# Matmuls of ones ahead of TensorE's waits in a decoder layer

### Which function is being tuned?

```
x = x + attn(layernorm(x))        # "t" and "c" below
x = x + wkv(w, u, layernorm(x), ctx)   # "d": a recurrence along the sequence
x = x + ffn(layernorm(x))         # 8 routed experts, 2 per token, and 2 shared experts

# attn
hh = time_shift(h)
k, v, r = [(h * m + hh * (1 - m)) @ W.T for m, W in ((mk, Wk), (mv, Wv), (mr, Wr))]
x = x + sigmoid(r) * (recurrence of k, v) @ Wo.T
kk = mix(layernorm(x)) @ Wkey.T
x = x + sigmoid(mix_r @ Wcr.T) * (silu(kk) @ Wval.T)

# ffn, experts of width 640
topk_w, topk_i = top_k(sigmoid(logits), 2)
out = sum over chosen e of topk_w[e] * (silu(x @ wg[e].T) * (x @ wu[e].T)) @ wd[e]
out = out + the same with both shared experts, unweighted
```

### What was edited?

A helper issues a given number of matmuls whose stationary operand is a 128x128 f16 tile of ones and whose moving operand is a column of it, repeated to the width of the PSUM place (512 columns, in down 256). They write, with start and stop set, into the place that the step's own first matmul then overwrites. Where needed, the wait for the place is put ahead of them and the wait for the step's input behind them. Their numbers by step and item stand in WARM: 26, 8 and 11 in t_turn, 6 and 7 in t_k, 9 in t_v, 3 and 2 in t_o, 14 in e_g0 and 10, 8 and 10 in the first three downs.

```diff
+WARM = dict(t_turn={0: 26, 1: 8, 3: 11}, t_k={0: 6, 1: 7}, t_v={3: 9}, t_o={0: 3, 1: 2}, e_g0={6: 14}, down={0: 10, 1: 8, 2: 10})
...
+            def keep_clock(ps, user, i):
+                for _ in range(WARM.get(user, {}).get(i, 0)):
+                    pe.matmul(ps, ones[:], ones[:, 0:1].to_broadcast([P, ps.shape[-1]]), start=True, stop=True)
+
...
             def t_turn(i):
+                after(pe, S["t_x1"], i)
+                keep_clock(pF, "t_turn", i)
                 pe.wait_ge(S["t_hn"], i + 1)
-                after(pe, S["t_x1"], i)
                 turn(pF, lambda n, c: F["hn"][:, n, c * P:(c + 1) * P], S["t_turned"])
...
                     pe.wait_ge(S["weights_in"][0], 16)
+                    ps = take_bank("t_" + n, i, evicted, i + 1)
+                    keep_clock(ps, "t_" + n, i)
                     pe.wait_ge(S["t_mix" + n], i + 1)
-                    project(take_bank("t_" + n, i, evicted, i + 1), w, F["mix" + n], S["t_" + n], range(HC))
+                    project(ps, w, F["mix" + n], S["t_" + n], range(HC))
...
             def t_o(i):
+                keep_clock(pF, "t_o", i)
                 pe.wait_ge(S["t_gated"], i + 1)
...
             def shared_part(ps, p, i, column, ready):
+                if ready is S["e_g"] and p == 0:
+                    keep_clock(ps, "e_g0", i)
                 pe.wait_ge(S["shared_x"][i % 2], 32 * (i // 2 + 1))
...
             def down(b, k, w):
-                pe.wait_ge(S["b_hT"][k], 16 * (b // 2 + 1) if isinstance(b, int) else 8 * (b - k) + 16)
                 if not isinstance(b, int) or b > 1:
                     pe.wait_ge(S["b_y"], b - 1)
+                if isinstance(b, int):
+                    keep_clock(pY[k], "down", b)
+                pe.wait_ge(S["b_hT"][k], 16 * (b // 2 + 1) if isinstance(b, int) else 8 * (b - k) + 16)
```

### What does the profiler show before the change?

The page is one execution under the profiler, slowest core; times in us unless marked ns, Lnnn a source line. Parts: engine busy times, 40 slices in busy tenths (PEclk is TensorE's granted clock), DMA queues, the critical chain, the costliest instruction groups (busy, mean ns, idle before and its releaser), DMA issues. The chain is left out here.

```text
span 656.5 us, 12646 instructions
## 1 busy us (share of the span) xinstructions
PE 580.3 (88%) x3815; PEld 455.0 (69%) x3815; DVE 421.8 (64%) x821; ACT 379.2 (58%) x646; POOL 179.8 (27%) x257
## 2 busy tenths in 40 slices
PE   1599878899999999999989697978998999999881
PEld 0477667788888888888978576845665666665551
DVE  3553685989789788868898698633544455444440
ACT  4687978988778877885884655321232233333220
POOL 3212333421452116310242012201222233222232
PEclk9989987999999999999999988998999999999995
DMA  6999622352254434284669979549777878877772
GB/s 223 399 411 348 256 90 33 123 140 89 83 169 137 148 99 143 99 309 153 156 223 305 343 230 330 181 96 179 101 110 109 116 112 122 117 117 115 111 112 27
DMA packets 126022, 111.02 MB, mean 169 GB/s; under 512 B 95504, under 2 KB 108688, under 8 KB 125584
## 3 DMA queue, kind: packets, MB, share of 16 engines
q1 hardware_dynamic: 118816, 100.85, 56.0%
q0 software_dynamic: 7152, 9.44, 8.3%
HBM read 45.19 MB, written 45.09 MB: 138 GB/s over the span
## 5 line engine op out<-in xcount | busy, mean ns | idle before, releaser
L1212 PE MATMUL psum<-xs,Ws 128*128 128x256 f16 x960 | 114.7, 275 | 11.1 <-DMA xs<-xrow 9.4
L1212 PEld LDWEIGHTS psum<-xs,Ws 128*128 128x128 f16 x960 | 94.5, 99 | 25.6 <-issue 7.4
L481 POOL DMA_INDIRECT out<-m_y,m_to x39 | 60.7, 1555 | 173.5 <-DMA out<-m_y,m_to 118.2
L1246 PE MATMUL psum<-W,m_x 128*128 x234 | 81.4, 348 | 7.1 <-issue 3.5
L1247 PE MATMUL psum<-W,m_x 128*128 x234 | 81.1, 347 | 0.0
L1248 PE MATMUL psum<-W,m_x 128*128 x234 | 81.1, 347 | 0.0
L1024 DVE TENSOR_TENSOR m_h<-m_sg,psum 128x512 f32<-128x512 f32 x39 | 26.8, 688 | 63.0 <-PE psum L1248 63.0
L670 ACT ACTIVATE m_sg<-psum 128x512 f32<-128x512 f32 x39 | 23.3, 597 | 71.8 <-PE psum L1248 71.8
L1246 PE MATMUL psum<-W,m_hT 128*128 x195 | 54.3, 279 | 9.3 <-DMA m_hT<-m_parts 9.2
L1110 PE MATMUL psum<-c_mk_,aw_c 128*128 128x256 f32 x256 | 60.5, 382 | 1.7 <-DVE g_h L992 0.8
L1117 PE MATMUL psum<-aw_c,c_st_ 128*128 128x256 f32 x256 | 59.7, 388 | 0.7 <-ACT c_st_ L580 0.7
(11 more groups left out here) (212 smaller groups left out, 1208.3 us busy)
## 6 DMA issues: line engine op xcount, KB each, us to landing
raw<-expert_w SPq DMA_DIRECT2D x40, 480.0 KB, 4.2
rows<-zeros SPq DMA_DIRECT2D x32, 544.0 KB, 11.3
pairs<-pair SPq DMA_DIRECT2D x32, 480.0 KB, 4.8
W<-pairs SPq DMA_DIRECT2D x7, 1920.0 KB, 9.7
xin<-x SPq DMA_DIRECT2D x8, 256.0 KB, 3.4
xres<-x SPq DMA_DIRECT2D x8, 256.0 KB, 3.6
ctxin<-ctx SPq DMA_DIRECT2D x8, 256.0 KB, 3.0
out<-x SPq DMA_DIRECT2D x8, 256.0 KB, 2.1
```

Source lines behind the costliest of these rows:

```text
L481: g.indirect_dma_start(out=out, out_offset=bass.IndirectOffsetOnAxis(ap=M["to"][at6][:], axis=0), in_=M["y"][at6 % 3][:], in_offset=None, ...
L1212: last = pe.matmul(ps[:, m * TOK:(m + 1) * TOK], Ws[:, s, part, at:at + P], x_part[c], start=(c == 0 and part == 0 and x_part is high), st ...
L1246: pe.matmul(ps, x_of(0, c), w_of(0, c), start=(c == 0), stop=False)
```

### How fast was the old version?

| what | before |
|---|---|
| median of 3 runs | 657.41 us |
| the profiled execution's own time | 658.79 us |
| its span | 656.5 us |
| PE busy | 580.3 us (88%), 3815 matmuls |
| VectorE busy | 421.8 us (64%) |
| ScalarE busy | 379.2 us (58%) |
| GpSimd busy | 179.8 us (27%) |
| DMA, mean | 169 GB/s |

### What happened to the run time?

Change in run time: -0.89%.

The kernel with the change took 650.19 us, median of 20 runs (646.41 to 655.6), against 656.07 us before, median of 20; the ratio is 0.9911, 95% interval 0.9882 to 0.9939. That is 5.8 us less, between 4.0 and 7.7. The profiled execution of the kernel after took 652.68 us.

A forecast was written before the change was run, and what follows sets the result against it. The prediction took TensorE's own order to bound the kernel up to about 430 us and accumulating scatters behind 450 us. Terms of 9 to 10, 1.4 and 1 to 2 us made about 12; two thirds, 7.5, gave 650 us, range 643 to 657.

The forecast's parts named there:

- Each slow group of eight f32 matmuls gives back 1.9 us, and the 32 matmuls at 85 us 1.6 us: Matmuls at 15.76, 100.12 and 84.93 us: full clock instead of slow saves 1.9 us per eight, 1.6 us for the 32.
- the forecast's terms for it: Item 3: 2.5 us for eight matmuls at 100.12 us, 1.6 us for 32 at 84.93 us, 0.5 for the turn before.
- Together 9 to 10 us ahead of 120 us: Start of the kernel: slow-clock time given back by all matmul groups behind waits before 120 us, 9 to 10 us.
- The term for item 0: Eight f32 matmuls at 15.76 us: 1.9 us from full clock, some 2.5 us with what follows or leads.
- The term for item 1: The wait before 33 us: filling it with ones gives another 2 us.
- 1.4 us at 379 us: Item 6's shared experts: 33 matmuls that took 5.22 us would take 3.8 at the warm rate, giving 1.4 us.
- 1 to 2 us from the first three downs: First three downs of the routed blocks: ones ahead of them may give 1 to 2 us.
- The 2.4 to 3.4 us forecast for the two: Item 6's shared experts and first three downs: 1.4 us at 379 us plus 1 to 2 us from the downs.
- Two thirds of 12 us arrive: Whole kernel: of about 12 us, 7.5 us arrive, given overrun waits, clock falls and chains shared with VectorE and ScalarE.
- The scatters keep their length and only start earlier: Behind 450 us: accumulating scatters, 24% of the span, keep their length and start earlier only if blocks ahead do.
- The strongest way to the other side, 659 us: the ones overrun their waits and the weight loads don't move: Where TensorE is late, ones overrun waits; weight loads near 370 and 450 us don't move earlier; nothing arrives, 659 us.

### Why was the prediction right in its time, and wrong in three of its terms?

Forecast were 650 us and a range of 643 to 657; measured were 650.19 us, against 656.07 before (ratio 0.9911, interval 0.9882 to 0.9939). That the two times agree to 0.2 us is luck: the forecast took 7.5 us off the 657.41 us that three runs had given, and the measured gain is 5.8 us off 656.07.

The main cause: ones matmuls in the first steps of items 0, 1 and 3 keep TensorE active while it waits, so most of the real matmuls behind these waits run at 2.4 instead of 1.2 GHz in the first 106 us. From 82 to 106 us, around the waits of item 3, the mean granted clock rose from 0.72 to 1.00. With these ones alone the kernel took 0.9865 of the time before (0.9809 to 0.992); with the ones left in place but 8 instead of 512 columns wide, 1.0005 (0.997 to 1.004). The Trainium skill, TensorE: Matmul & The Clock Gate, section "Part 1: The HAM clock gate", says of this clock that "the default state is throttled, and activity releases the throttle". By that rule narrow ones, which kept TensorE busy for 0.86 us of the first wait where the wide ones did for 7.86, should leave the clock as it was. The unchanged time agrees; the one trace of the narrow ones agrees at 33 and 85 us, but at 100 us its matmuls ran at full clock.

Point by point:

- *Each slow group of eight f32 matmuls gives back 1.9 us, and the 32 matmuls at 85 us 1.6 us.* Right in size: item 1's k (its first projection) went from 3.75 to 1.99 us, item 3's v (the second) from 3.75 to 1.99, the 32 matmuls from 8.85 to 7.16. At item 3 all of it arrived: the lead over the kernel before grew by 4.8 us there, where the forecast's terms for it sum to 4.6.
- *Together 9 to 10 us ahead of 120 us.* Too much: the lead there was 6.19 us in the trace of the change, 7.35 us with the ones of the first 106 us alone and 7.55 us with more ones. The term for item 0 (2.5 us) failed. Its k still took 3.78 us in the trace of the change, and the lead at the next item's turn was 0.35 us; where k took 1.99, it was 1.5 and 1.7 us and no more. The term for item 1 (2 us) came to 1.0: its three projections took the lead from 0.4 to 2.1 us, but 0.7 us of that was lost in the very next wait, for VectorE.
- *1.4 us at 379 us.* This step failed. 14 ones ended 2.48 us ahead of the transfer, and the 60 matmuls took 8.39 us against 8.17 before. With 24 ones they took 6.72 us in the one trace taken, but then TensorE waited 1.30 us for VectorE, and its next turn began 8.02 us after the first of the 60, against 8.01 before the change. The prediction counted the slow matmuls, and neither how much idle time the ones would leave before them nor the wait for VectorE behind them.
- *1 to 2 us from the first three downs.* Not seen: the lead was 4.03 us at the first gate_up and 3.7 and 3.5 at the first two scatters, and without these ones it fell in the same way, from 6.1 to 5.9 and 5.6. With only the downs' ones and those of item 6 the ratio was 0.9971 (0.9941 to 1.0), so both together are worth 1.9 us, between 0 and 3.9. The 2.4 to 3.4 us forecast for the two lie inside that; it is the traces that show none of it.
- *Two thirds of 12 us arrive.* The sum was too high and the discount made up for most of it: 7.5 us were forecast and 5.8 arrived (4.0 to 7.7). The lead of 6.19 us arrived nearly whole, since TensorE is the bound from 106 to 330 us and the lead stays constant to 0.01 us there; 2.2 us were lost between 330 and 430 us to DMA and slow clock, and 1.5 came back by the last scatter.
- *The scatters keep their length and only start earlier.* Right: 188.8 us from the third to the last against 188.0.
- *The strongest way to the other side, 659 us: the ones overrun their waits and the weight loads don't move.* It didn't come. Item 3's turn starts 2.61 us after the first of its 11 ones whether they are wide or 8 columns narrow, so they delay nothing; behind the other ones of the t steps and of item 6 the trace has idle time or a wait that goes on. Only the ones ahead of the second and third down, 0.9 and 1.1 us long, are followed by no idle time. Narrow ones in the same places held 0.2 and 0.3 us, also with no idle time behind them, so there the wide ones seem to overrun by some 0.7 to 0.9 us; no run shows what that cost in the whole.

### What carries over to other kernels?

Filling a long wait with matmuls into a free PSUM place pays where the work behind it lies ahead of a long stretch bound by TensorE: what is gained there is carried on (here unchanged from 106 to 330 us). It needs wide matmuls, enough of them to leave little idle time before the input, and a wait for the place that comes before the wait for the input. Count the gain from the idle time that remains, not from the wait that was there, and expect a part of it to go into the next wait on another engine.

### What did the runs show of the hardware that wasn't expected?

- Nearly the same wait can end at either clock. Item 3's v took 3.75 us behind an idle wait of 3.75 us, 3.75 and 2.52 us behind waits of 3.79 us, and 1.99 us behind one of 3.19 us with nine narrow ones ahead of it. Item 0's k took 3.78 and 2.39 us where its 26 ones left 2.27 and 2.25 us idle. The Trainium skill, TensorE: Matmul & The Clock Gate, section "Part 1: The HAM clock gate", tells something like it of a kernel's start, that the number of slow matmuls there differs between runs of one kernel; these traces show it at waits inside a kernel as well.
- Behind waits that wide ones filled in part, the traces are all of one kind, at item 0's turn, item 1's k, item 3's v and item 6: where 0.70, 1.23, 1.44 or 1.80 us stayed idle, the clock held, and where 2.25, 2.27, 2.48 or 3.07 us did, it fell.
- At the start of a trace the granted clock that the views give can't be trusted. In the trace of the kernel before it reads 1.00 from the start, while eight matmuls at 15.76 us took 3.75 us, the length they have elsewhere at a granted clock of 0.50. The first record of the clock in that trace stands at 20.2 us; eight matmuls at 21.50 us took 1.89 us, as the clock says.

```profile
12.00:16.00 4.00, 1.16 (x5) 0.79 (x5) 1.08 (x3) 3.04 (x7) 0.17 (x2) 1.00 0.89 299
16.00:20.00 4.00, 4.00 (x10) 3.19 (x11) 1.91 (x5) 2.99 (x8) 2.86 (x8) 1.00 0.96 364
```

  (Stretch, its length, busy time of PE, PEld, DVE, ACT and POOL with their instructions, granted clock, DMA share, GB/s.) The lengths of equal matmuls are the surer clock.
- The 36 blocks from the third to the last scatter, the same code in all kernels, took between 185.9 and 191.1 us in eight traces. So a lead read from two single executions can be off by some 3 us at the end of the kernel. From 106 to 330 us it is constant to 0.01 us within one pair of traces, but another execution can have another lead there: with the narrow ones it was 3.22 us, though their median gained nothing.
